# Attention and quantised feed-forward on eight cores: norms by a Heron step in four rounds, the last attended row tile in two banks

## Chip, cores and metric

One Trainium2 chip, all 8 cores, float32 data. The metric is the time on the device, in microseconds, of the slowest core. The cores share nothing during the run: each computes 256 of the 2048 rows of the result.

## What is computed

```
h   = layernorm(x)                       # x: 2048 x 256
q, k, v = h @ w_q + b_q, h @ w_k + b_k, h @ w_v + b_v      # 16 heads of 128
logits  = q k^T / sqrt(128), causal      # row i sees keys 0..i
y   = x + softmax(logits) v @ w_o + b_o
out = y + qdq(layernorm(y)) @ qdq(w_ffn)^T
# qdq: each block of 128 values over (its largest / 448), rounded to fp8 e4m3, and back
```

The key bias drops out of the softmax and isn't loaded.

## The kernel before

Every product of float32 matrices is made of three matmuls on a high and a low part of each operand (L502 to L506), so each result is written to PSUM, copied by ScalarE as the high part and subtracted by VectorE as the low part. Weights and normed rows are split by GpSimd (L443 to L448, L478 to L486).

A core owns rows c, c+8, c+16 and so on, in two row tiles of 128. The 16 heads go in four quads; a quad and a row tile make a unit v of eight. A unit's scores are taken in fills of one 512-column bank (four heads by 128 rows): 5 fills in even units, 13 in odd ones. Keys and values are never built: queries are multiplied with w_k (step u) and scored against the transposed normed rows, and the weighted sum is taken over the normed rows (step V) and multiplied with w_v afterwards (step a). The last column of those rows is 1 in place of a feature, so that the product bank also holds the sums of the exponentials.

The work of each engine is a hand-written string of letters (L117 to L128), one letter per step, and the engine runs them in that order, each step with its own waits on semaphores. The letters: o, transposes of the core's own normed rows; n, statistics of a group of rows (group 0 the core's own, 1 to 4 the quarters of x); d, its square root on ScalarE; l, the norm's factors on VectorE; h, a quarter's normed rows (ScalarE) and their split (GpSimd); x, transposes of a quarter (4 tiles, one column half c); q and u, queries and queries times w_k; S, a score fill; M, running maximum; C, copy of a score bank to logits; t and m, maximum transposed, reduced and spread; B, E, H, L, subtraction of the maximum, exponential, its high and its low part; V, product with the rows; c, the product's high and low part; s and r, the sums copied (ScalarE), transposed (TensorE) and inverted (VectorE); a, attended heads; p, output projection, added to y; e and w, the quantised feed-forward weight; Z, R and D, statistics, quantisation and root of y's row tile r; z and f, its transposes and the feed-forward; W, a weight half split by GpSimd; b, the addition of b_o to y by GpSimd; i, 16 dummy transposes (L692 to L695); j and k, loads of ScalarE's function tables; G, high parts of the first four weight halves; F, the load of w_ffn.

The beginnings and ends of the strings, written out, with unit or quad and fill:

```
TensorE before: o i q0.0 q0.1 u0.0.0 i x0.0 x0.1 u0.1.0 u0.0.1 u0.1.1 x1.0 x1.1 q1.0 S0.0 S0.1 S0.2 x2.0 x2.1
                S0.3 q1.1 S0.4 S1.0 x3.0 x3.1 t0 S1.1 S1.2 m0 S1.3 S1.4 u1.0.0 u1.1.0 S1.5 .. S1.12 V0.0 V0.1
                .. V7.12 z0 r7 f0 a3.1 p3.2 p3.3 z1 f1
TensorE after:  o q0.0 q0.1 u0.0.0 x0.0 u0.1.0 x0.1 u0.0.1 u0.1.1 x1.0 x1.1 q1.0 q1.1 S0.0 S0.1 S0.2 x2.0 x2.1
                S0.3 S0.4 S1.0 t0 S1.1 .. S1.4 m0 S1.5 S1.6 S1.7 x3.0 x3.1 S1.8 u1.0.0 u1.1.0 S1.9 .. S1.12 V0.0 V0.1
                .. V7.12 z0 f0 a3.1 a3.2 r7 p3.2 p3.3 z1 f1
VectorE before: n0 l0 o n1 q0.0 l1 n2 n3 q0.1 u0.0.0 l2 y u0.1.0 u0.0.1 x0.0 x0.1 n4 u0.1.1 x1.0 x1.1 l3 M l4 ..
VectorE after:  n0 l0 o n1 q0.0 l1 n2 q0.1 n3 u0.0.0 x0.0 l2 x0.1 u0.1.0 u0.0.1 y n4 u0.1.1 x1.0 x1.1 l3 q1.0 q1.1 M ..
GpSimd before:  W W W W h W W b h W W h W W h W ..      after:  W W W W h W W h W W h W W h W W b W ..
```

Near 267 us (unit 6 ends, unit 7 begins) TensorE had V6.4 p2.1 p2.2 p2.3 V7.0, and has V6.4 r5 p2.1 p2.2 p2.3 V7.0; r5 stood between two score fills of unit 7. ScalarE had s6 c6.0 c6.1 and has c6.0 s6 E c6.1; at the end it had s7 c7.0 c7.1 z0 a3.1 and has c7.0 c7.1 z0 s7 a3.1 a3.2.

The steps o, q, u, t, r, a, p and w of TensorE take two PSUM banks in turn, in their order (L508): a step may start when the step two places earlier has been read. Score fills take three banks in turn, and a fill waits for the copy of the fill three before it. SP's queue loads, in order: own rows, two halves of w_q, the bias column, two halves of w_k, then x by quarters, b_o, and the later weight halves, each when the half two before it has been split (L420). ScalarE's copies of unit 1 write over the space that x and b_o lie in, so they wait for that quarter's split and transposes, and from the ninth on for step b (L789 to L794).

Places that the prediction names: L899 to L905, norm of the own rows; L910 to L919, of a quarter; L924, the bias column scaled; L461, GpSimd's low part of the first weights; L485, of a quarter's rows; L998, step L; L808 to L813, step s; L637 to L661, a and p; L682 to L689 and L1116 to L1126, f.

Of the kernel before, what the change touches and what calls it, by code (L numbers as in the profile page):

```python
# [13 lines left out]
P = 128  # L14
# [12 lines left out]
GROUPS = KT // GROUP  # L27
SCALE = float(P) ** -0.5
# [9 lines left out]
WARM_MORE = 16  # L38
# [37 lines left out]
def last_fill(v):  # L76
# [4 lines left out]
ALL_PAIRS = [(n, p) for n in range(QUADS) for p in range(2)]  # L81
ALL_GROUPS = [(g, c) for g in range(GROUPS) for c in range(DC)]
# [13 lines left out]
           for kind in kinds for half in range(2)]  # L96
# [3 lines left out]

PE_KINDS = {"i": [(k,) for k in range(2)], "o": [("own",)], "x": ALL_GROUPS, "q": ALL_PAIRS, "u": KEYED, "S": ALL_FILLS, "t": ALL_UNITS, "m": ALL_UNITS,
            "V": ALL_FILLS, "r": ALL_UNITS, "a": ALL_PAIRS, "p": PROJECTED, "w": [("weight",)], "z": ROW_TILES, "f": ROW_TILES}
ACT_KINDS = {"d": [(k,) for k in range(GROUPS + 1)], "G": WEIGHTS[:FIRST_WEIGHTS], "h": [(g,) for g in range(GROUPS)],
             "o": [("own",)], "x": ALL_GROUPS, "q": ALL_PAIRS, "u": KEYED, "s": ALL_UNITS, "C": ALL_FILLS, "E": ALL_FILLS, "H": ALL_FILLS,
             "c": [(v, c) for v in range(UNITS) for c in range(DC)], "a": ALL_PAIRS, "w": [("weight",)], "D": ROW_TILES, "z": ROW_TILES,
             "k": [("root",)], "j": [("exponential",)], "F": [("load",)]}
DVE_KINDS = {"n": [(k,) for k in range(GROUPS + 1)], "l": [(k,) for k in range(GROUPS + 1)], "o": [("own",)], "x": ALL_GROUPS,
# [3 lines left out]
             "a": ALL_PAIRS, "p": PROJECTED, "e": [(k,) for k in range(FP8_STEPS + 1)], "y": [("mask",)], "w": [("weight",)],  # L111
# [41 lines left out]
def attention_ffn(nc, x, x_own, columns, key_no, w_q, w_k_t, w_v, w_v_last, w_o, b_o, w_ffn, out):  # L153
    with ExitStack() as ctx:
# [158 lines left out]
        def end_bank(r):  # L313
            return score[:, r, :]
# [4 lines left out]
        def head_part(part_, n, p):  # L319


            if n < QUADS - 1:
                return part_[:, 2 * p:2 * p + 2, :]
            return part_[:, :, p * P:(p + 1) * P]

        def pieces(n, p):


            if n < QUADS - 1:
                return [(2 * p + i, slice(0, OWN), i * OWN) for i in range(2)]  # L330
            return [(e, slice(p * P, (p + 1) * P), e * P) for e in range(QUAD)]
# [42 lines left out]

        def norm_scratch(k):

            tiles = slice(0, HALVES) if k == 0 else slice(HALVES + GROUP * (k - 1), HALVES + GROUP * k)
            return [t[:, tiles, :] if len(t.shape) == 3 else t[:, tiles] for t in first_norms]
# [56 lines left out]
        def _(pool):  # L435
# [16 lines left out]
            def weight(kind, n, half):  # L452
# [48 lines left out]
        def _(pe):  # L501
# [135 lines left out]
            def attended(n, p):  # L637

                weights_there("v", n)
                units = HALVES * n + (p + 1 if n == QUADS - 1 else HALVES)  # L640
# [9 lines left out]
            def projected(n, k):  # L650
# [3 lines left out]
                split_read("a", n, r if n == QUADS - 1 else 1)  # L654
# [27 lines left out]
            def ffn(r):  # L682

                split_read("w", "weight")
                pe.wait_ge(quant_t_done, r + 1)
                for b in range(DC):
                    rows = yq_t[:, b, r * P:(r + 1) * P]
                    pe.matmul(end_bank(r)[:, b * DM:(b + 1) * DM], rows, wf_t_hi[:, b, :], start=True, stop=False)
                    mm = pe.matmul(end_bank(r)[:, b * DM:(b + 1) * DM], rows, wf_t_lo[:, b, :], start=False, stop=True)  # L689
                mm.then_inc(ffn_done, 1)  # L690

            def warm(_):  # L692

                for _ in range(WARM_MORE):
                    pe.transpose(score[:, 0, 0:P], ident[:, :], ident[:, :])  # L695

            step = {"i": warm, "o": own, "x": transposed, "q": query, "u": keyed_query, "S": scores, "t": top, "m": max_shift,
# [11 lines left out]
        def _(act):  # L709
            def deviation(k):  # L710
                act.wait_ge(var_done, k + 1)
                if k == 0:
                    act.wait_ge(eps_done, 1)
                _, moments, std, *_ = norm_scratch(k)
# [46 lines left out]
            def attended(n, p):  # L761
# [7 lines left out]
                act.activation(dst, shared_bank("a", n, p).rearrange("p (h q) -> p h q", h=dst.shape[1]), ACT.Copy)\  # L769
# [91 lines left out]
        def _(dve):  # L861
# [30 lines left out]
            def norm(k):  # L892
# [3 lines left out]
                _, moments, std, rstd, shift = norm_scratch(k)  # L896
# [12 lines left out]
                first, newton, last = (max_rows[:, i * GROUP:i * GROUP + n] for i in range(3))  # L909
                dve.reciprocal(first, std).then_inc(dve_step, 1)  # L910
                linked[0] += 1
                link(dve.reciprocal(rstd, std))
                link(dve.tensor_tensor(newton, first, rstd, ALU.mult))
                link(dve.scalar_tensor_tensor(newton, moments[:, :, 1], LN_EPS, newton, ALU.add, ALU.mult))
                link(dve.tensor_scalar(newton, newton, -0.5, 1.5, ALU.mult, ALU.add))
# [260 lines left out]
```

## Time and profile before

| | us |
|---|---|
| median of 3 runs | 318.93 (318.26 to 319.3) |
| the profiled execution, its own time | 320.05 |
| its span, slowest core (7) | 318.4 |
| spans of cores 0 to 6 | 314.6, 315.3, 314.5, 311.3, 314.0, 314.2, 316.5 |
| busy: TensorE, VectorE, ScalarE, GpSimd | 293.3 (92%), 227.3 (71%), 171.3 (54%), 86.1 (27%) |

Times in the rows are microseconds from the core's first instruction. A group of equal instructions in a row (x16) runs from the given start for the given time. "Idle before" names what the engine waited for. The granted clock is given as a share of TensorE's full clock: 1.0 is 2.4 GHz, 0.5 is 1.2 GHz.

### The profile page before, as it was taken

What the parts mean: (1) busy time and instruction counts of PE and PEld (TensorE: products, weight loads), DVE (VectorE), ACT (ScalarE), POOL (GpSimd) and SP (SyncE); (2) the same over time, 40 slices, a digit from 0 to 9 for tenths busy, and PEclk for the clock granted to TensorE, in tenths of its full rate; (3) what the DMA queues carried; (4) which work ended last, traced back from release to release, by engine and by line L of the source; (5) the groups of instructions that cost most, each with busy time, mean ns of one, the idle gap of its engine ahead of it and who ended that gap; (6) DMA issues with size and microseconds to landing.
All of it is one profiled execution on the core that took longest, in us unless ns stands there. A gap on an engine that the chain in (4) does not pass through costs nothing.

```text
span 318.4 us, 6386 instructions; the slowest of 8 cores (311.3 to 318.4 us)
## 1 busy us (share of the span) xinstructions
PE 293.3 (92%) x1811; PEld 267.3 (84%) x1811; DVE 227.3 (71%) x501; ACT 171.3 (54%) x325; POOL 86.1 (27%) x86
## 2 busy tenths in 40 slices
PE   7767999899999999999999999999999998998832
PEld 7757988799988899988898899998888997888731
DVE  3588789848998456799447856499686859995263
ACT  3276956645976452479336723397566327663200
POOL 1529979723000007072400066000000080400000
PEclk9797999999999999999999999999999999999675
DMA  5872122313000001122200013000000011000000
GB/s 145 220 156 68 30 75 65 78 57 102 0 0 2 1 3 33 35 66 67 81 21 2 0 36 115 20 1 1 2 0 20 16 37 33 0 3 1 16 2 16
DMA packets 10643, 12.95 MB, mean 41 GB/s; under 512 B 880, under 2 KB 8048, under 8 KB 10608
## 3 DMA queue, kind: packets, MB, share of 16 engines
q1 hardware_dynamic: 10336, 12.27, 14.3%
q8 instruction: 16, 0.26, 0.4%
q10 hardware_dynamic: 272, 0.26, 0.3%
q14 instruction: 19, 0.16, 0.2%
HBM read 12.26 MB, written 0.26 MB: 39 GB/s over the span
## 4 chain that ended last, share of the span: by engine, by line
PE 86%; DVE 6%; issue 4%; ACT 2%; DMA 1%; DVEq 0%; ACTq 0%
PE product L505 32%; PE score L505 31%; PE shared L505 15%; PE max_rows L604 1%; PE shared L593 1%; PE shared L634 1%; DMA y<-x_own 1%; PE score L585 1%; PE score L695 1%; PE product L529 1%; DVE logits L905 1%; ACT c_hi L820 1%; DVE logits L885 1%; DVE y L1023 1%; DVE ht_lo L871 0%
## 5 line engine op out<-in xcount | busy, mean ns | idle before, releaser
L795 ACT ACTIVATE logits<-score 128x512 f32<-128x512 f32 (+1 forms) x72 | 40.8, 573 | 55.1 <-DVE largest L979 43.3
L505 PE MATMUL score<-u_hi,ht_hi 128*128 128x512 f32 (+3 forms) x192 | 66.5, 347 | 1.4 <-ACT logits L795 1.4
L505 PE MATMUL product<-p_hi,h_hi 128*128 128x512 f32 (+3 forms) x192 | 66.0, 344 | 0.4 <-DVE c_lo L871 0.4
L505 PE MATMUL score<-u_lo,ht_hi 128*128 128x512 f32 (+3 forms) x192 | 65.2, 340 | 0.0
L505 PE MATMUL product<-p_lo,h_hi 128*128 128x512 f32 (+3 forms) x192 | 65.2, 339 | 0.0
L505 PE MATMUL score<-u_hi,ht_lo 128*128 128x512 f32 (+3 forms) x192 | 65.1, 340 | 0.0
L505 PE MATMUL product<-p_hi,h_lo 128*128 128x512 f32 (+3 forms) x192 | 65.1, 340 | 0.0
L979 DVE TENSOR_TENSOR largest<-score,largest 128x512 f32<-128x512 f32 (+7 forms) x88 | 45.7, 520 | 20.5 <-PE score L585 9.8
L998 DVE TENSOR_TENSOR p_lo<-logits,p_hi 128x512 fp32r<-128x512 f32 (+1 forms) x72 | 50.0, 711 | 8.1 <-ACT p_hi L806 7.8
L799 ACT ACTIVATE logits<-logits 128x512 f32<-128x512 f32 (+1 forms) x72 | 41.8, 601 | 24.6 <-DVE logits L993 24.5
L993 DVE TENSOR_TENSOR logits<-logits,max_rows 128x512 f32<-128x512 f32 (+3 forms) x96 | 45.9, 522 | 8.0 <-PE max_rows L604 8.0
L806 ACT ACTIVATE p_hi<-logits 128x512 fp32r<-128x512 f32 (+1 forms) x72 | 42.4, 601 | 9.9 <-PE product L505 8.3
L474 POOL TENSOR_TENSOR raw<-raw,base 128x512 f32<-128x512 f32 (+1 forms) x8 | 10.8, 1346 | 133.1 <-PE shared L505 131.7
L505 PEld LDWEIGHTS score<-u_hi,ht_hi 128*128 128x128 f32 x192 | 36.3, 189 | 4.9 <-issue 1.9
L505 PEld LDWEIGHTS product<-p_hi,h_hi 128*128 128x128 f32 x192 | 36.3, 189 | 3.6 <-issue 0.5
L505 PEld LDWEIGHTS score<-u_hi,ht_lo 128*128 128x128 f32 x192 | 36.3, 189 | 3.6
L505 PEld LDWEIGHTS product<-p_hi,h_lo 128*128 128x128 f32 x192 | 36.2, 189 | 3.6
L505 PEld LDWEIGHTS product<-p_lo,h_hi 128*128 128x128 f32 x192 | 36.3, 189 | 3.1
L505 PEld LDWEIGHTS score<-u_lo,ht_hi 128*128 128x128 f32 x192 | 36.4, 189 | 2.8
L1023 DVE SCALAR_TENSOR_TENSOR y<-shared,inverse,y 128x256 f32<-128x256 f32 x32 | 15.4, 483 | 6.1 <-PE shared L505 3.4
L871 DVE TENSOR_TENSOR u_lo<-shared,u_hi 128x512 fp32r<-128x512 f32 x17 | 11.6, 686 | 6.7 <-ACT u_hi L779 6.2
L779 ACT ACTIVATE u_hi<-shared 128x512 fp32r<-128x512 f32 x16 | 9.4, 595 | 12.1 <-PE shared L505 11.3
(141 smaller groups left out, 487.8 us busy)
## 6 DMA issues: line engine op xcount, KB each, us to landing
logits<-x SPq DMA_DIRECT2D x4, 512.0 KB, 5.7
raw<-w_v SPq DMA_DIRECT2D x8, 256.0 KB, 3.8
raw<-w_o SPq DMA_DIRECT2D x8, 256.0 KB, 2.7
raw<-w_q SPq DMA_DIRECT2D x6, 256.0 KB, 3.6
raw<-w_k_t SPq DMA_DIRECT2D x6, 256.0 KB, 2.8
base<-w_v_last SPq DMA_DIRECT2D x4, 256.0 KB, 3.4
logits<-w_q SPq DMA_DIRECT2D x2, 256.0 KB, 5.0
logits<-w_k_t SPq DMA_DIRECT2D x2, 256.0 KB, 5.2
```

Source lines behind the costliest of these rows:

```text
L474: pool.tensor_tensor(src[rows, :], src[rows, :], base[rows, :], ALU.subtract).then_inc(base_taken, 1)
L505: mm = pe.matmul(dst, lhs[a], rhs[b], start=start and i == 0, stop=stop and i == 2)
L529: mm = pe.transpose(product[:, c, i * P:(i + 1) * P], x_rows[:, g * GROUP + i, c * P:(c + 1) * P], ident[:, :])
L779: act.activation(u_hi[:, c, :, 2 * p:2 * p + 2, :], src, ACT.Copy).then_inc(bank_hi_done, 1)
L795: act.activation(logit_cols(v, f), score_bank(v, f)[:, 0:fill_width(v, f)], ACT.Copy).then_inc(copied, 1)
L799: act.activation(logit_cols(v, f), logit_cols(v, f), ACT.Exp).then_inc(exp_done, 1)
L806: act.activation(part(p_hi, v, f), logit_cols(v, f), ACT.Copy).then_inc(hi_done, 1)
L871: return dve.tensor_tensor(dst, src, hi_part.bitcast(F32), ALU.subtract)
L979: dve.tensor_tensor(dst, src, dst, ALU.max).then_inc(max_step, 1)
L993: dve.tensor_tensor(cols, cols, unit_cols(max_rows[:, :], seg), ALU.subtract).then_inc(sub_done, 1)
L998: dve.tensor_tensor(part(p_lo, v, f), logit_cols(v, f), part(p_hi, v, f).bitcast(F32), ALU.subtract)\
L1023: ins = dve.scalar_tensor_tensor(y[:, r, :], shared_bank("p", n, k)[:, i * DM:(i + 1) * DM], inverse[:, 2 * n + r, e:e + 1], y[:, r, :], A ...
```

## The change

- The norm's factor is no longer one over the root with a Newton step. With s the root from ScalarE and w the variance with epsilon, VectorE takes w/s + s, whose reciprocal is half of the wanted factor (a Heron step). For the own rows the missing 2 is put in the scale of the two evictions behind it; for the others it is a multiplication. norm_done now counts two per round.
- Quarters 2 and 3 of x are normed in one round, after both have their statistics (four rounds with the own rows, five before).
- GpSimd's first weight waits until the own rows are normed.
- The 2 x 16 dummy transposes after the start are gone; the 31 at the start stay.
- Of the last quad, the second row tile's attended heads come in two steps of two heads, in two banks; the last totals are copied after c7.0, c7.1 and z0, and wait for c_lo.
- The feed-forward's two column halves go to two banks, each with a count of its own.
- The four strings are new throughout.

```diff
+NORMS = 4
-WARM_MORE = 16
+ATTENDED = [(n, p) for n in range(QUADS - 1) for p in range(2)] + [(QUADS - 1, p) for p in range(3)]
...
-        def end_bank(r):
-            return score[:, r, :]
+        def end_bank(b):
+            return score[:, b, 0:DM]
...
-            return part_[:, :, p * P:(p + 1) * P]
+            if p == 0:
+                return part_[:, :, 0:P]
+            return part_[:, 2 * p - 2:2 * p, P:OWN]
...
-            return [(e, slice(p * P, (p + 1) * P), e * P) for e in range(QUAD)]
+            if p == 0:
+                return [(e, slice(0, P), e * P) for e in range(QUAD)]
+            return [(2 * p - 2 + i, slice(P, OWN), i * P) for i in range(2)]
...
+        def norm_steps(k):
+            return norm_tiles(k, k if k < NORMS - 1 else GROUPS)
...
                 if k < FIRST_WEIGHTS:
+                    if k == 0:
+                        pool.wait_ge(h_done, 1)
                     pool.wait_ge(first_hi_done, k + 1)
...
-                split_read("a", n, r if n == QUADS - 1 else 1)
+                split_read("a", n, 1 if n < QUADS - 1 else max(k - 1, 0))
...
                 pe.wait_ge(quant_t_done, r + 1)
+                need(pe, result_done, r)
                 for b in range(DC):
...
-                mm.then_inc(ffn_done, 1)
+                    pe.matmul(end_bank(b), rows, wf_t_lo[:, b, :], start=False, stop=True).then_inc(ffn_done, 1)
...
-                act.wait_ge(var_done, k + 1)
+                act.wait_ge(var_done, k + 1 if k < NORMS - 1 else GROUPS + 1)
...
-                act.wait_ge(norm_done, g + 1)
+                act.wait_ge(norm_done, 2 * min(g + 1, NORMS - 1))
...
+                if v == UNITS - 1:
+                    act.wait_ge(c_lo_done, DC * UNITS)
                 act.activation(sum_row[:, :], product[:, DC - 1, :], ACT.Copy).then_inc(sum_copied, 1)
...
                     link(dve.reciprocal(rstd, std))
-                    link(dve.tensor_tensor(shift, rstd, rstd, ALU.mult))
-                    link(dve.scalar_tensor_tensor(shift, moments[:, :, 1], LN_EPS, shift, ALU.add, ALU.mult))
-                    link(dve.tensor_scalar(shift, shift, -0.5, 1.5, ALU.mult, ALU.add))
-                    link(dve.tensor_tensor(rstd, rstd, shift, ALU.mult))
+                    link(dve.scalar_tensor_tensor(shift, moments[:, :, 1], LN_EPS, rstd, ALU.add, ALU.mult))
+                    link(dve.tensor_tensor(shift, shift, std, ALU.add))
+                    link(dve.reciprocal(rstd, shift))
...
+                link(dve.reciprocal(first, std))
+                link(dve.scalar_tensor_tensor(twice, moments[:, :, 1], LN_EPS, first, ALU.add, ALU.mult))
+                link(dve.tensor_tensor(twice, twice, std, ALU.add))
+                link(dve.reciprocal(half, twice))
+                dve.tensor_scalar(rstd, half, 2.0, None, ALU.mult).then_inc(norm_done, 1)
+                dve.scalar_tensor_tensor(shift, moments[:, :, 0], -2.0, half, ALU.mult, ALU.mult).then_inc(norm_done, 1)
...
-                dve.wait_ge(ffn_done, r + 1)
                 dve.wait_ge(root_steps[r], ROOT_STEPS)
                 for b in range(DC):
                     k = r * DC + b
+                    dve.wait_ge(ffn_done, k + 1)
```

## Rows read from the trace of the kernel before

**Rows 1.** Span and mean granted clock of each core, the slowest

```profile
core 7: 318.4 us, clock 0.961
```

**Rows 2.** The page's 40 slices, busy and granted clock in tenths

```profile
PE   7767999899999999999999999999999998998832
...
PEclk9797999999999999999999999999999999999675
```

**Rows 3.** Chain of core 7 in order: start us, us, what

```profile
31.74 1.40 PE score L505 x6
...
65.56 3.30 PE product L505 x18
...
274.20 0.46 PE shared L634 x4
...
296.56 5.08 PE shared L505 x24
...
315.81 0.48 DVE y L1121
```

**Rows 4.** Chain of core 6

```profile
32.34 2.19 PE score L505 x6
...
66.66 3.28 PE product L505 x18
...
297.62 2.88 PE shared L505 x24
...
313.96 0.48 DVE y L1121
```

**Rows 5.** Timeline of core 7, VectorE: start us, us, engine, line, operation

```profile
7.30 2.70 DVE L905 TENSOR_SCALAR logits<-y,logits 128x256 f32<-128x256 f32 x2
...
17.52 0.17 DVE L910 RECIPROCAL max_rows<-logits 128x4 f32<-128x4 f32 x1
...
19.26 0.16 DVE L919 SCALAR_TENSOR_TENSOR logits<-logits,max_rows 128x4 f32<-128x4 f32 x1 [0.34 <-DVE logits L918]
...
51.34 3.90 DVE L998 TENSOR_TENSOR p_lo<-logits,p_hi 128x512 fp32r<-128x512 f32 x2
```

**Rows 6.** Timeline of core 7, GpSimd

```profile
7.31 2.54 POOL L461 TENSOR_TENSOR wq_lo<-logits,wq_hi 128x512 fp32r<-128x512 f32 x2 [5.41 <-ACT wq_hi L731]
...
51.28 2.40 POOL L485 TENSOR_TENSOR h_lo<-logits,h_hi 128x1020 fp32r<-128x1020 f32 x1
```

**Rows 7.** Timeline of core 6, VectorE

```profile
7.05 0.73 DVE L905 TENSOR_SCALAR logits<-y,logits 128x256 f32<-128x256 f32 x2
9.43 1.09 DVE L924 TENSOR_SCALAR bq_col<-column 128x16 f32<-128x16 f32 x1 [1.64 <-ACT own_t_hi L735]
...
19.43 1.40 DVE L885 BATCH_NORM_STATS2 logits<-logits 128x6 f32<-128x256 f32 x4 [0.61 <-DMA logits<-x]
```

**Rows 8.** Timeline of core 7, TensorE

```profile
11.03 3.16 PE L695 MATMUL score<-ident 128*128 128x128 f32 x16
```

**Rows 9.** Timeline of core 6, GpSimd

```profile
25.03 0.62 POOL L445 TENSOR_SCALAR wq_hi<-raw 128x512 fp32r<-128x512 f32 x1 [1.96 <-DMA raw<-w_q]
...
27.05 0.62 POOL L445 TENSOR_SCALAR wq_hi<-raw 128x512 fp32r<-128x512 f32 x1
...
58.23 1.55 POOL L447 TENSOR_TENSOR wo_lo<-raw,wo_hi 128x512 fp32r<-128x512 f32 x1
```

**Rows 10.** Chain of core 3

```profile
29.36 1.38 PE score L505 x6
...
61.44 3.28 PE product L505 x18
```

**Rows 11.** Timeline of core 7, ScalarE, the tail

```profile
293.81 0.60 ACT L813 ACTIVATE sum_row<-product 128x512 f32<-128x512 f32 x1 [3.73 <-PE product L505]
...
313.32 0.39 ACT L834 ACTIVATE u_hi<-score 128x256 fp32r<-128x256 f32 x1 [4.36 <-PE score L679]
```

**Rows 12.** Groups by shape, VectorE: count, busy us, mean ns

```profile
L998 DVE TENSOR_TENSOR p_lo<-logits,p_hi 128x256 fp32r<-128x256 f32 x8 | 3.7, 464 | 0.6 <-ACT p_hi L806 0.6
```

More of the change, by code:

```diff
@@ L98 @@
 FIRST_WEIGHTS = 4
[L101 to L103 removed]
+PE_KINDS = {"o": [("own",)], "x": ALL_GROUPS, "q": ALL_PAIRS, "u": KEYED, "S": ALL_FILLS, "t": ALL_UNITS, "m": ALL_UNITS,
+            "V": ALL_FILLS, "r": ALL_UNITS, "a": ATTENDED, "p": PROJECTED, "w": [("weight",)], "z": ROW_TILES, "f": ROW_TILES}
+ACT_KINDS = {"d": [(k,) for k in range(NORMS)], "G": WEIGHTS[:FIRST_WEIGHTS], "h": [(g,) for g in range(GROUPS)],
              "o": [("own",)], "x": ALL_GROUPS, "q": ALL_PAIRS, "u": KEYED, "s": ALL_UNITS, "C": ALL_FILLS, "E": ALL_FILLS, "H": ALL_FILLS,
[L105 removed]
+             "c": [(v, c) for v in range(UNITS) for c in range(DC)], "a": ATTENDED, "w": [("weight",)], "D": ROW_TILES, "z": ROW_TILES,
              "k": [("root",)], "j": [("exponential",)], "F": [("load",)]}
[L107 removed]
+DVE_KINDS = {"n": [(k,) for k in range(GROUPS + 1)], "l": [(k,) for k in range(NORMS)], "o": [("own",)], "x": ALL_GROUPS,
              "q": ALL_PAIRS, "u": KEYED,
@@ L110 @@
              "L": ALL_FILLS, "c": [(v, c) for v in range(UNITS) for c in range(DC)], "r": ALL_UNITS,
-             "a": ALL_PAIRS, "p": PROJECTED, "e": [(k,) for k in range(FP8_STEPS + 1)], "y": [("mask",)], "w": [("weight",)],
+             "a": ATTENDED, "p": PROJECTED, "e": [(k,) for k in range(FP8_STEPS + 1)], "y": [("mask",)], "w": [("weight",)],
              "Z": [(r, k) for r in range(HALVES) for k in range(ROW_STEPS)],
@@ L373, in norm_rows, with norm_tiles @@
             return x_rows[:, GROUP * (k - 1):GROUP * k, :]
+        def norm_tiles(first, last):
+            tiles = slice(0, HALVES) if first == 0 else slice(HALVES + GROUP * (first - 1), HALVES + GROUP * last)
+            return [t[:, tiles, :] if len(t.shape) == 3 else t[:, tiles] for t in first_norms]
         def norm_scratch(k):
-            tiles = slice(0, HALVES) if k == 0 else slice(HALVES + GROUP * (k - 1), HALVES + GROUP * k)
-            return [t[:, tiles, :] if len(t.shape) == 3 else t[:, tiles] for t in first_norms]
+            return norm_tiles(k, k)
+        def norm_steps(k):
+            return norm_tiles(k, k if k < NORMS - 1 else GROUPS)
         @block.sync
@@ L639, in attended @@
                 weights_there("v", n)
-                units = HALVES * n + (p + 1 if n == QUADS - 1 else HALVES)
+                units = UNITS - 1 if (n, p) == (QUADS - 1, 0) else HALVES * (n + 1)
                 pe.wait_ge(c_lo_done, DC * units)
@@ L685, in ffn @@
                 pe.wait_ge(quant_t_done, r + 1)
+                need(pe, result_done, r)
                 for b in range(DC):
                     rows = yq_t[:, b, r * P:(r + 1) * P]
-                    pe.matmul(end_bank(r)[:, b * DM:(b + 1) * DM], rows, wf_t_hi[:, b, :], start=True, stop=False)
-                    mm = pe.matmul(end_bank(r)[:, b * DM:(b + 1) * DM], rows, wf_t_lo[:, b, :], start=False, stop=True)
-                mm.then_inc(ffn_done, 1)
[L692 to L697, printed above, removed]
+                    pe.matmul(end_bank(b), rows, wf_t_hi[:, b, :], start=True, stop=False)
+                    pe.matmul(end_bank(b), rows, wf_t_lo[:, b, :], start=False, stop=True).then_inc(ffn_done, 1)
+            step = {"o": own, "x": transposed, "q": query, "u": keyed_query, "S": scores, "t": top, "m": max_shift,
                     "V": weighted, "r": sums, "a": attended, "p": projected, "w": ffn_weight,
@@ L907, in norm @@
                     return
[L909 to L915, printed above, removed]
-                dve.tensor_tensor(last, newton, rstd, ALU.mult).then_inc(dve_step, 1)
-                linked[0] += 1
-                link(dve.tensor_tensor(rstd, newton, rstd, ALU.mult))
-                dve.scalar_tensor_tensor(shift, moments[:, :, 0], -1.0, last, ALU.mult, ALU.mult).then_inc(norm_done, 1)
+                first, twice, half = (max_rows[:, i * 2 * GROUP:i * 2 * GROUP + n] for i in range(3))
+                link(dve.reciprocal(first, std))
[4 more added lines that the diff above has]
+                dve.scalar_tensor_tensor(shift, moments[:, :, 0], -2.0, half, ALU.mult, ALU.mult).then_inc(norm_done, 1)
             def own(_):
@@ L948, in attended @@
                 dst = head_part(head_lo, n, p)
-                rest(dst, shared_bank("a", n, p).rearrange("p (h q) -> p h q", h=dst.shape[1]), head_part(head_hi, n, p))\
+                src = shared_bank("a", n, p)[:, 0:dst.shape[1] * dst.shape[2]]
+                rest(dst, src.rearrange("p (h q) -> p h q", h=dst.shape[1]), head_part(head_hi, n, p))\
                     .then_inc(bank_read, 1)
```

37 lines of the change are left out of this document (19 added, 18 removed).

## The prediction, made before the changed kernel was run

> **What bounds the kernel now.** I first read the spans of the cores: the profiled execution took 320.05 us, its slowest core 7 318.4 us [rows 1], so 1.65 us lie around the span. Its own time is 1.12 us above the median of the runs, 318.93; the sum below is made against 320.05 and then moved down by 1.12. Then the busy tenths [rows 2]: TensorE stands at nine from the fifth slice on, but for eights near 57, 267 and from 288 us and the end, so work saved on another engine between 65 and 260 us is worth nothing. What can move is the opening, one short stall near 267 us, and the tail. The chains of core 7 and core 6 [rows 3, 4] give the anchor. From the first product matmul (step V of unit 0) to the last y, core 6 needs 313.96+0.48-66.66 = 247.8 us and core 7 315.81+0.48-65.56 = 250.7. The 2.9 between them stands in one place: the 24 matmuls of the last attended step take 5.08 us at 296.56 on core 7 and 2.88 at 297.62 on core 6 (0.21 against 0.12 us each), the rest in the matmuls behind them. The granted clock had fallen to its lower level on core 7. So a core's end is the time of its first product plus 247.8, plus 2.9 if the clock falls in the tail, plus 2.1 for the last store and the end. Core 6 would have ended at 316.5, a time of 318.2, close to the lowest run.
>
> **The opening, part by part.** (1) Own norm. Five linked steps of about 0.27 us become four: -0.27. The two tensor_scalars over y take 2.70 us on core 7 because they overlap GpSimd's two subtractions of 2.54 [rows 5, 6]; on core 6, where they start ahead of GpSimd, 0.73 [rows 7]. The new wait puts GpSimd behind them on every core: -1.97 on core 7, 0 on core 6. Own rows are ready at about 7.7 instead of 10.0. Queued behind the wait on GpSimd: first q splits (now 7.8 to 10.3), k splits, all later ones.
>
> (2) What is late next: with GpSimd now busy from 7.8 to 10.3, VectorE's small bias step (L924) falls into it, as it does on core 6, where a 128x16 tensor_scalar takes 1.09 us [rows 7]. own_t_lo then ends at 10.9 and the first query starts at 11.1, as on core 6, instead of 14.0 on core 7, where the last dummy ends at 14.19 [rows 8]: -2.9. By the distances of core 6, the dummies stood ahead of that query for about 0.9 of the 2.9.
> The Trainium skill, "SBUF — State Buffer", section "SBUF: two separate sides", has the port pair of VectorE and GpSimd as an exclusive lock held for a whole instruction; by it the wait only moves the collision from the large operation to the small one, which rows 7 bear out with 1.09 us.
>
> (3) Without dummies TensorE idles from 8.4 to 11.1. In [rows 2] the granted clock is at 0.7 in the second and the fourth slice even with dummies. At the lower level the 24 query matmuls take 5.1 instead of 2.9 (0.21 or 0.12 each, as above), of which 1.1 (the first 12) lie on the path; at the other end nothing.
>
> (4) Rows. A norm of a group costs 19.26+0.16-17.52 = 1.9 us on VectorE [rows 5]; the new one has four dependent steps and two at the end, some 1.3: -0.6 for groups 0 and 1, and groups 2 and 3 share one: -2.5. In all -3.7 us of VectorE, which the opening keeps busiest, and one root less on ScalarE. The merged norm waits for the last quarter's rows too, and behind it on ScalarE stand the table load, both q evictions and both row passes; I have them end at about 35.5, and TensorE asks for them at 37.5, after three score fills. But the third quarter of x can't be had early: on core 6 VectorE waits for its transfer until 19.43 [rows 7], and q weights of quad 1 land at 25.03 [rows 9]. SP's queue is untouched, so from there on the gain shrinks: statistics of that group -0.5 to -1, its successor norm and row pass about -2, transposes of group 1 at about 27.
>
> (5) Then the order: q(1,1) now stands ahead of the first scores, so the first score (31.74 on core 7, 32.34 on core 6) comes no earlier: with group 1 transposed at 27.8 or, on core 6, the q splits done at 29.1 (two halves of 2.0 from 25.03 [rows 9]) and 12+12 matmuls of 2.9 to 5.1 us behind that I get 30.7 to 34.2, and take 32.4 for the worst cores, since the late transfers decide there. From the first score to the first product TensorE needs 61.44-29.36 = 32.1 us on core 3, which is nearly without a stall [rows 10]; less q(1,1), 12 matmuls of 0.12, that is 30.6. First product: 63.0, between 61.3 and 64.8. On core 7 it stood at 65.56, so **-2.6**: first score +0.7, q(1,1) -1.5, and -1.8 for the stall that core 7 has over core 3. That stall comes from VectorE's two subtractions of 3.90 us at 51.34 beside GpSimd's row split of 51.28 [rows 5, 6]; in the new order the row split is over by about 50 and these subtractions stand three to four us later. If it stays, 1.9 come back.
>
> **The saturated stretch.** The product, score and weight work is the same. Orders differ throughout; VectorE has 71% of the span busy and ScalarE 54%, so a feasible order exists; I price it at nothing, bounded by -1.5 (all the idle time near 267) and +3.8 (a second stall like rows 5's). Near 267 r(5) is moved into the hole that TensorE spends waiting for y and c_lo, and c_hi(0) goes ahead of the totals: its four transposes, 0.46 [rows 3], hidden and 0.15 of waiting, **-0.6**.
>
> **The tail.** After the last product ScalarE copies the totals first, 0.49 net ahead of c_hi [rows 11]: they go behind: -0.49. The last attended step: then 512 columns on ScalarE (0.60) and 512 on VectorE (0.69 as other 512-column operations there) before p(3,2) may start; in halves the last one costs 0.39 [rows 11] and 0.43 to 0.46 [rows 12]: -0.47. It is no more than that: p(3,2) takes the bank behind r(7), so it still waits for the second half's read, and r(7), four transposes, is hidden under that wait. The last ffn: VectorE starts on the first column half while TensorE does the second, two matmuls of 0.21: -0.4, as y's second operation (315.81) [rows 3] then follows 0.4 earlier. A norm step less in the way: -0.05. The two added waits cost nothing: the totals wait for c_lo, behind them stand only the attended evictions, which come 1.5 later; the ffn's wait for the first row's result, done 15 us before. Together **-1.4**; bounds -1.0 and -1.8.
>
> The sum: 320.05-2.6-0.6-1.4 = 315.4; less 1.12: **314.2 us**.
>
> **Rivals.** *Clock.* No dummies, a longer empty hole before the last attended step (r(7) left it), so the lower level holds from 11 to the first scores on all cores, and a tail at the lower level is met on one core in each execution. For it: core 7's tail; against: core 6 kept the full level behind a similar hole [rows 4]. First product 64.8, tail fall always: 64.8+247.8-2.0+2.9+2.1+1.65 = 317.3. Chance 0.20. The Trainium skill's "TensorE: Matmul & The Clock Gate", Part 1, says that the throttled state is the default and activity lifts it; rule and [rows 2] together speak against removing the dummies.
>
> *Gain hidden by something else:* VectorE's and GpSimd's collision over the p subtractions stays (+1.9), and one stall of some 2 us appears in the saturated stretch: 314.2+3.9 = 318.1 to 319. Chance 0.12.
>
> *Slower:* one mechanism, the residual step b. It now stands on GpSimd behind the o splits, and ScalarE's ninth copy of unit 1 waits for it, and through it the twelfth score fill, then everything. On core 6 the o splits end at 58.23+1.55 = 59.8 [rows 9]; not advanced, b would end at 61.1, while TensorE wants that copy by 60.6. Each us later is a us lost; from 64 on the gain of the opening is gone, and from about 69 the kernel is slower by over 0.3%; at 70, 320.5. For it: GpSimd's chain depends on transfers that come no earlier; against: it has lost b and starts its rows earlier. Chance 0.05. A change without effect (the wait on GpSimd never waits) is excluded on core 7.
>
> **Numbers.** The forecast's case has 0.63: 311.5 to 316.3. The range reaches over the clock rival and part of the hidden one: 311.3 to 318.1. 0.3% of 318.93 is 0.96 us, about what a measurement of this kernel can tell. Faster (under 317.97): 0.63+0.17 of the clock rival+0.04 = 0.84; same 0.10; slower 0.06.
>
> **What the profile will show.** Right: L905's pair at 0.7 us on every core and own transposes by 8; L924 near 1.0; first queries at 11.1; first products at 61 to 64 and within 3 us of each other; no 3.9 us pair of p subtractions; c_hi directly behind the last product; 0.4 less between last score matmul and last y. Wrong: first products at 65 or later, a wait of TensorE on a ninth copy of unit 1, or idle slices between 70 and 260.

## The result, and the profile after

Over 20 runs each the changed kernel takes 320.06 us (median; 318.73 to 323.18), the kernel before 318.52 (316.82 to 320.49): a ratio of 1.0046, 95% interval 1.0024 to 1.0067. Forecast were 314.2 us, 311.3 to 318.1; it is 0.5% slower instead. The profiled execution took 320.19 us. Spans of cores 0 to 3, the clock beside them (cores 4 to 7: 315.0 to 317.7 us):

```profile
core 0: 314.6 us, clock 0.976
core 1: 318.6 us, clock 0.966
core 2: 316.9 us, clock 0.961
core 3: 315.3 us, clock 0.970
```

The page's slices of the slowest core, 1, beside [rows 2]: without dummies the clock is lower in the third slice (5 for 9) and the fifth (8 for 9). From 16 to 24 us it is 0.76 on the mean of the eight cores, before 0.96. The dip of busy time that stood near 267 us is now in the slice from 271 us.

```profile
PE   7465999999999999989999999999999999899832
...
PEclk9957899999999999999999999999999999999995
```

To find where the time went I followed each step of TensorE's order through the timeline of every core. Four instants cut a run into opening, saturated stretch and tail: first score fill S0.0, first product fill V0.0, last product fill of unit 7, V7.12, and p(3,2). V0.0 and V7.12 begin with these rows, core 3 before, then after:

```profile
61.28 0.47 PE L505 MATMUL product<-p_hi,h_hi 128*128 128x512 f32 x1
...
288.29 0.31 PE L505 MATMUL product<-p_hi,h_hi 128*128 128x256 f32 x1
```

```profile
63.26 0.47 PE L520 MATMUL product<-p_hi,h_hi 128*128 128x512 f32 x1
...
294.01 0.31 PE L520 MATMUL product<-p_hi,h_hi 128*128 128x256 f32 x1
```

Means over the cores:

| | before | after |
|---|---|---|
| first query | 12.1 | 11.6 |
| S0.0 | 30.8 | 31.9 |
| V0.0 (slowest core) | 63.9 (66.5) | 63.8 (66.5) |
| V0.0 to V7.12 | 227.0 | 230.7 |
| V7.12 to p(3,2), clock at its full level | 8.8 | 7.4 |
| p(3,2) to the end, clock at its full level | 14.2 | 13.9 |

The row from V0.0 to V7.12 is steady: 227.0 or 227.1 on all eight cores before, 230.2 to 231.0 after. Opening -0.1, stretch +3.6 (3.7 on core 3), tail -1.4 and -0.3: +1.8 us on a core at the full clock, inside the interval of the measured +1.5 (0.8 to 2.1). The slowest core decides, and where the clock fell ahead of p(3,2), on cores 0 and 7 before and on 2, 5 and 6 after, it cost 2.9 us in the execution before (core 7: 11.0 for 8.8, and 10.4 for 9.7 behind it) and 1.6 in this one (8.4 for 7.4, 10.4 for 9.8).

**Opening.** VectorE of core 3, to be held against [rows 5, 7]:

```profile
6.79 0.74 DVE L919 TENSOR_SCALAR logits<-y,logits 128x256 f32<-128x256 f32 x2
9.17 1.09 DVE L934 TENSOR_SCALAR bq_col<-column 128x16 f32<-128x16 f32 x1 [1.64 <-ACT own_t_hi L745]
...
14.57 0.17 DVE L924 RECIPROCAL max_rows<-logits 128x4 f32<-128x4 f32 x1
...
15.78 0.15 DVE L929 SCALAR_TENSOR_TENSOR logits<-logits,max_rows 128x4 f32<-128x4 f32 x1
```

The pair over y takes 0.73 or 0.74 on every core, the bias step 1.03 to 1.09 beside GpSimd on six cores, a group's norm 15.78+0.15-14.57 = 1.36. That is as forecast. On cores 4 and 5 the bias step starts only at 11.5, beside no GpSimd step, and the first query comes at 13.1 and 13.0 instead of about 11.1. VectorE of core 4:

```profile
11.55 0.17 DVE L934 TENSOR_SCALAR bq_col<-column 128x16 f32<-128x16 f32 x1 [4.10 <-ACT own_t_hi L745]
```

But what TensorE of core 1 waits for from 14 to 66 us is this:

```profile
PE product L544 <- ACT logits L733: 3.3, 2, 2.8
PE shared L520 <- POOL wq_lo L459: 1.8, 1, 1.8
PE shared L520 <- DVE u_lo L885: 1.5, 1, 1.5
```

And GpSimd there:

```profile
25.68 0.62 POOL L457 TENSOR_SCALAR wq_hi<-raw 128x512 fp32r<-128x512 f32 x1 [2.69 <-DMA raw<-w_q]
```

Quad 1's w_q is split from 25.4 to 25.7 on cores 1, 4 and 5, whose first scores come at 34.8, 33.1 and 33.0, and from 22.1 to 22.8 on the others, whose scores start at 29.9 to 31.5. On core 1 the split waits for its own transfer; on 4 and 5 it stands behind the row split of a quarter of x that landed 2.3 us later than on core 3 (statistics from 14.4 instead of 12.1). Late transfers set the first score. Then VectorE and GpSimd of core 3:

```profile
55.76 4.82 DVE L1009 TENSOR_TENSOR p_lo<-logits,p_hi 128x512 fp32r<-128x512 f32 x4
```

```profile
53.45 1.74 POOL L507 TENSOR_TENSOR y<-y,logits 128x512 f32<-128x512 f32 x1
55.16 0.62 POOL L457 TENSOR_SCALAR wq_hi<-raw 128x512 fp32r<-128x512 f32 x1
55.93 1.66 POOL L459 TENSOR_TENSOR wq_lo<-raw,wq_hi 128x512 fp32r<-128x512 f32 x1
57.56 1.06 POOL L457 TENSOR_SCALAR wq_hi<-raw 128x512 fp32r<-128x512 f32 x1
```

Four p subtractions of usually 0.6 each take 4.82, beside the splits for quad 2.

**Saturated stretch.** TensorE's waits of core 3 from 63 to 300 us (in all, times, longest):

```profile
PE shared L520 <- DVE y L1034: 1.7, 2, 1.1
PE score L704 <- ACT u_hi L848: 1.4, 1, 1.4
PE shared L520 <- DVE inverse L1021: 0.6, 1, 0.6
PE shared L520 <- DVE head_lo L949: 0.4, 1, 0.4
```

Only the first, third and fourth lie in the stretch; the 1.4 belong to the tail. Step by step against before the 3.7 of this core are: 1.1 at q(2,1) (137 us), 0.4 at u(2,1,0) (144 us), 0.2 at p(2,1) to p(2,3), the rest in pieces of 0.1 to 0.35. The waits that the profile names there are for VectorE. VectorE from 66 to 290 us on core 3 (count, busy us, mean ns, idle before):

```profile
L1009 DVE TENSOR_TENSOR p_lo<-logits,p_hi 128x512 fp32r<-128x512 f32 (+1 forms) x67 | 49.4, 750 | 17.2 <-ACT p_hi L817 17.1
```

The same 67 instructions before:

```profile
L998 DVE TENSOR_TENSOR p_lo<-logits,p_hi 128x512 fp32r<-128x512 f32 (+1 forms) x67 | 43.5, 665 | 8.1 <-ACT p_hi L806 7.8
```

In the changed kernel 15 of the 67 run beside a step of GpSimd and take 1.10 us each, the other 52 take 0.65; before, 4 run beside one. One place of it, VectorE and GpSimd:

```profile
141.18 2.38 DVE L1009 TENSOR_TENSOR p_lo<-logits,p_hi 128x512 fp32r<-128x512 f32 x2
143.49 0.86 DVE L949 SCALAR_TENSOR_TENSOR head_lo<-shared,bq_col,head_hi 128x256 fp32r<-128x256 f32 x2
144.27 0.68 DVE L885 TENSOR_TENSOR u_lo<-shared,u_hi 128x512 fp32r<-128x512 f32 x1
144.87 1.27 DVE L1004 TENSOR_TENSOR logits<-logits,max_rows 128x512 f32<-128x512 f32 x2
...
151.89 4.42 DVE L1009 TENSOR_TENSOR p_lo<-logits,p_hi 128x512 fp32r<-128x512 f32 x4
```

```profile
141.29 1.72 POOL L459 TENSOR_TENSOR wq_lo<-raw,wq_hi 128x512 fp32r<-128x512 f32 x1
142.99 1.06 POOL L457 TENSOR_SCALAR wq_hi<-raw 128x512 fp32r<-128x512 f32 x1
144.19 1.29 POOL L459 TENSOR_TENSOR wq_lo<-raw,wq_hi 128x512 fp32r<-128x512 f32 x1
```

head_lo, for which TensorE waits at 144 us, stands behind two subtractions that take twice their time.

**Tail.** ScalarE of core 0, beside [rows 11]: c_hi ahead of the totals, and halves of 0.38 where one of 512 columns stood.

```profile
294.42 1.09 ACT L834 ACTIVATE c_hi<-product 128x512 fp32r<-128x512 f32 x2 [6.89 <-PE product L520]
...
296.51 0.60 ACT L827 ACTIVATE sum_row<-product 128x512 f32<-128x512 f32 x1 [0.72 <-DVE c_lo L885]
298.40 0.38 ACT L780 ACTIVATE head_hi<-shared 128x256 fp32r<-128x256 f32 x1 [1.29 <-PE shared L520]
```

### The profile page after: what moved, and what is told of

Its sections match the earlier page's. It is cut to its first block, busy times and chain, and to the rows that moved or that the text cites. A ratio compares the mean times of both kernels' runs of the same rounds, so it can differ in the third digit from the quotient of the medians.

```text
span 318.6 us, 6309 instructions; the slowest of 8 cores (314.6 to 318.6 us)
## 1 busy us (share of the span) xinstructions
PE 289.6 (91%) x1779; PEld 261.9 (82%) x1779; DVE 229.9 (72%) x487; ACT 172.5 (54%) x325; POOL 88.7 (28%) x86
## 4 chain that ended last, share of the span: by engine, by line
PE 75%; DVE 8%; DMA 7%; issue 6%; ACT 2%; POOL 1%; SPq 1%; DVEq 0%; ACTq 0%; POOLq 0%
PE score L520 31%; PE product L520 27%; PE shared L520 12%; DMA raw<-w_q 3%; DVE y L1034 2%; DMA logits<-w_q 2%; DMA logits<-x 2%; PE shared L608 1%; DVE logits L1004 1%; PE max_rows L619 1%; DVE p_lo L1009 1%; PE score L600 1%; PE shared L649 1%; PE product L544 1%; POOL wq_lo L459 0%
## 5 line engine op out<-in xcount | busy, mean ns | idle before, releaser
L1009 DVE TENSOR_TENSOR p_lo<-logits,p_hi 128x512 fp32r<-128x512 f32 (+1 forms) x72 | 54.9, 778 | 17.2 <-ACT p_hi L817 17.1
L1004 DVE TENSOR_TENSOR logits<-logits,max_rows 128x512 f32<-128x512 f32 (+3 forms) x96 | 45.7, 522 | 4.6 <-PE max_rows L619 4.6
L885 DVE TENSOR_TENSOR c_lo<-product,c_hi 128x512 fp32r<-128x512 f32 x16 | 10.7, 681 | 10.0 <-ACT c_hi L834 9.9
L834 ACT ACTIVATE c_hi<-product 128x512 fp32r<-128x512 f32 x16 | 9.3, 595 | 15.8 <-PE product L520 15.7
```

Of the source, the lines that this page charges most:

```text
L834: act.activation(c_hi[:, c, :, v % 2 * P:(v % 2 + 1) * P], product[:, c, :].rearrange("p (h q) -> p h q", h=QUAD), ACT.Copy).then_inc(c_hi ...
L885: return dve.tensor_tensor(dst, src, hi_part.bitcast(F32), ALU.subtract)
L1004: dve.tensor_tensor(cols, cols, unit_cols(max_rows[:, :], seg), ALU.subtract).then_inc(sub_done, 1)
L1009: dve.tensor_tensor(part(p_lo, v, f), logit_cols(v, f), part(p_hi, v, f).bitcast(F32), ALU.subtract)\
```

## The experiments

Ratios are to the kernel before on the same chip, with 95% intervals; other columns are means over cores of the profiled execution, us. e9 and e10 leave a part of the computation out. The first two columns scatter by up to 0.9 between executions of the same opening, the third by 0.1, but where a range stands.

| run | S0.0 | V0.0 | to V7.12 | ratio |
|---|---|---|---|---|
| e1_old_middle | 31.8 | 63.7 | 227.3 | 0.9944 (0.9918-0.9969) |
| e2_new_middle | 31.7 | 64.7 | 229.6-230.2 | 1.0085 (1.0055-1.0115) |
| e3_tail_only | 31.4 | 64.5 | 227.0 | 0.9955 (0.9938-0.9972) |
| e4_tail_and_wait | 31.0 | 63.8 | 227.1 | 0.9954 (0.9930-0.9979) |
| e5_one_swap | 32.1 | 64.0 | 230.1-230.8 | 1.0035 (1.0010-1.0059) |
| e6_three_moves | 32.3 | 64.2 | 232.0-233.7 | 1.0116 (1.0078-1.0155) |
| e7_no_dummies | 30.8 | 63.9 | 227.1 | 0.9977 (0.9951-1.0002) |
| e8_dummies_back | 32.2 | 64.0 | 227.3 | 0.9921 (0.9895-0.9946) |
| e9_new_less_gpsimd | 31.2 | 62.0 | 227.6-227.9 | 0.9943 (0.9911-0.9975) |
| e10_old_less_gpsimd | 31.5 | 62.5 | 227.3 | 0.9893 (0.9859-0.9926) |
| e11_queries_later | 28.9 | 64.6 | 227.3 | 0.9985 (0.9955-1.0016) |
| e12_half_new | 31.5 | 63.4 | 229.9-230.2 | 1.0018 (0.9997-1.0038) |
| e13_wq_late | 31.9 | 62.7 | 227.3 | 0.9907 (0.9873-0.9941) |
| e14_wo_late | 31.9 | 62.6 | 227.3-227.5 | 0.9909 (0.9871-0.9947) |
| e15_wo_late_bare | 32.3 | 63.0 | 227.3 | 0.9867 (0.9827-0.9907) |

**Which part costs: the order.** Behind V0.0, and behind V7.12, both orders have done the same steps on each engine, so their middles can be exchanged.

```diff
-PE_ORDER, ACT_ORDER, DVE_ORDER = new
+PE_ORDER  = new[:40] + old[42:224] + new[222:]
+ACT_ORDER = new[:57] + old[58:295] + new[294:]
+DVE_ORDER = new[:64] + old[65:358] + new[357:]
```

> The changed kernel, but between the first product matmuls and the last of unit 7 every engine has the order of the kernel before; opening (four norm rounds, Heron step, no dummies, GpSimd's wait) and tail stay changed. Theory 1 (the new order of the saturated stretch is what costs): the stretch from V0.0 to V7.12 on TensorE falls from 231 to 227 us on every core, the time from 320.1 to 316.4. Rival (opening, missing dummies or the changed state of the queues behind it slow the stretch): stretch 231, time 320.

> The kernel before, but with the changed kernel's order between the first product matmuls and the last of unit 7; opening and tail are those of before. Theory 1: stretch V0.0 to V7.12 rises from 227 to 230.7, the time from 318.5 to 322.2. Rival: stretch 227, time 318.5.

The stretch goes with the order, in both directions: 230.7 to 227.3 and 227.0 to about 230. The changed kernel with the old middle is 1.0% faster than with its own, and faster than the kernel before.

**The tail alone.** The kernel before with three parts of the change and the tail of its order (e3), then with one wait more (e4):

```diff
+ATTENDED = [(n, p) for n in range(QUADS - 1) for p in range(2)] + [(QUADS - 1, p) for p in range(3)]
...
+                if v == UNITS - 1:
+                    act.wait_ge(c_lo_done, DC * UNITS)
...
+                    dve.wait_ge(ffn_done, k + 1)
...
+                    if k == 0:
+                        pool.wait_ge(h_done, 1)
```

> The kernel before with the changed tail alone: last row tile of the attended step in two banks, totals behind c_hi, ffn in two banks by column half. Theory 1: stretch 227 as before, from V7.12 to p(3,2) 7.4 instead of 8.8 us, time 1.4 below before: 317.1. Rival (gain of the tail is eaten behind p(3,2) or by the clock): within 0.3 of before, 318.5.

> As e3_tail_only, and GpSimd's first w_q split waits for the own rows; norms, dummies and order of the opening are those of before. The own rows' pair takes 0.73 us on every core. Theory 1 (transfers of the third quarter of x and of w_q decide the first score, so an earlier first query brings nothing): first product as before, at most 66.5 on the slowest core, time 317.1. Rival (cores whose own rows were late, 2 and 7 among them, get the lead through to the first product): first product of the slowest core at 65, time 315.6.

The tail brings 0.45%, 1.4 us, as predicted: -1.1 from V7.12 to p(3,2), which reads 7.7 and not 7.4, and -0.3 behind it. (From V0.0 to p(3,2) e1 and e3 need the same 234.7 us; e1 has 0.3 more of it ahead of V7.12.) GpSimd's wait adds nothing to it that these intervals can show (0.9955, 0.9954), nor does the whole changed opening: e1 has 0.9944.

**Mending single waits.** A number behind a letter counts the steps of that letter from 0: p2 is p(0,2), q5 is q(2,1), B27 the subtraction of fill 27.

```diff
-DVE: p2 L25 B26 B27 p3 c4 c5
+DVE: p2 L25 B26 p3 B27 c4 c5
```

> The changed kernel with one step of VectorE moved: the subtraction of the maxima B27 (two instructions of 1.28 us) stands behind the reads of p(0,3) again, as before the change, instead of ahead of them. Theory 1 (q(2,1) waits 1.11 us because these two instructions stand ahead of the read that frees its bank): the wait falls to 0.1 or less, the stretch V0.0 to V7.12 from 230.8 to 229.7 us, the time by 1.1, to a ratio of 1.001 against before where the changed kernel has 1.0046. Rival (the bank would be late anyway, or exponentials of B27 are late next): stretch 230.5 or more, ratio 1.004.

e6 has this swap and two more moves:

```diff
-DVE: q4 L26 B29 L27 L28 q5 u8
+DVE: q4 L26 B29 q5 L27 L28 u8
-PE:  S67 S68 a4 S69 S70 S71 a5 t7 V54 V55 m7 p8 V56 V57 V58 r5 p9
+PE:  S67 r5 S68 a4 S69 S70 S71 a5 t7 V54 V55 m7 p8 V56 V57 V58 p9
```

VectorE's part of r(5) moves with it, from ahead of p9 to ahead of a4.

> As e5_one_swap, and two more moves: VectorE's part of q(2,1) stands ahead of the two subtractions of p (L27, L28) instead of behind them, and r(5) stands behind S66/S67 of unit 7, ahead of a(2,0), instead of directly ahead of p(2,1). Theory 1: u(2,1,0) no longer waits 0.35 to 0.67 us for head_lo (-0.4), and the block r(5), p(2,1), p(2,2), p(2,3) loses the two waits on a bank behind r(5) of which 0.2 was new (-0.2): stretch 229.1 us, ratio 0.999. Rival (each move puts another wait in its place): stretch 229.7 as in e5, ratio 1.001.

Theory 1 missed here as to size. The waits of core 3 with one swap, then with three moves:

```profile
PE shared L520 <- DVE y L1034: 1.1, 2, 0.6
...
PE shared L520 <- DVE head_lo L949: 0.4, 1, 0.4
PE product L520 <- DVE c_lo L885: 0.2, 1, 0.2
```

```profile
PE shared L520 <- DVE y L1034: 2.3, 2, 1.8
...
PE shared L520 <- DVE u_lo L885: 0.7, 1, 0.7
```

The wait at q(2,1) halves to 0.5, but V3.0 behind it now follows 0.4 later (0.2 of it a wait for c_lo) and u(2,1,0) waits 0.1 more: the rival. Three moves lengthen the stretch by 2.3 us more: p(2,3) alone waits 1.8. I read this as VectorE being late there as a whole, so that whatever goes ahead delays another step.

**Why it is late.**

```diff
+                if k >= WEIGHT_NO["q", 2, 0]:
+                    src, hi, lo = (t[:, 0:8] for t in (src, hi, lo))
                 split(src, hi, lo, weight_hi_done, weight_split, k - FIRST_WEIGHTS)
...
+                    cols = slice(0, COLS if n == 0 else 8)
```

> The changed kernel with GpSimd's splits of the weights cut down to 8 of their 512 columns from the third quarter of w_q on (most of those parts of the weights are left as they were, so this part of the computation is left out); all instructions and waits stay. In the changed kernel 15 subtractions of p on core 3 took 8.5 us more than their usual 0.61 each because a split of GpSimd runs beside them; before, 5 took 1.9 more. Theory 1a (the new order lays VectorE's subtractions of p onto GpSimd's splits, and the waits of TensorE are that delay): the slow ones after 63 us go, and the stretch V0.0 to V7.12 falls from 230.8 to 228.0 us or less. Theory 1b (the order alone is tighter, whatever GpSimd does): stretch 230 or more.

> e1_old_middle with the same cut in GpSimd's splits (the same part of the computation left out). Theory 1a and 1b alike: the stretch stays near 227.3 us, at most 0.5 less, as only 3 subtractions of p are slow in it there. Rival (weights that arrive late bound both orders): 225.5 or less.

With the new order the stretch falls by 3.0 us, to 227.6-227.9; with the old one it stays at 227.3. Of the 3.6 us 3.0 thus need the new order and GpSimd's work together; the order by itself is worth 0.3 to 0.6. VectorE of core 3 in e9, the same line and stretch:

```profile
L1012 DVE TENSOR_TENSOR p_lo<-logits,p_hi 128x512 fp32r<-128x512 f32 (+1 forms) x67 | 43.2, 658 | 17.8 <-ACT p_hi L820 17.7
```

Busy time is back at 43.2. The idle of 17.8 us for ScalarE's p_hi, which the old order keeps near 8, stays, and so costs TensorE next to nothing. The cut also shortens GpSimd's own steps and lets transfers start earlier; core 3 shows no wait of TensorE on a weight in this stretch in either trace, so I put the gain down to VectorE. The changed kernel with all its work left in and GpSimd's splits of this stretch only moved in time was not run.

> The changed kernel with its own order up to p(0,3) and unit 3's first product, and the order of the kernel before from there to the last product of unit 7. Theory 1, by where the two traces part: 1.6 us of the 3.7 have arisen by p(0,3), 1.1 at q(2,1), 1.0 behind. If q(2,1)'s wait comes from the order ahead of it, stretch 229.5 to 229.8 and ratio 1.001; if from the order behind it, stretch 228.5 and ratio 0.998. Rival (the loss is spread over the later units, and the traces part only by chance): 230.5.

```diff
+PE_ORDER  = new[:96] + old[98:224] + new[222:]
+ACT_ORDER = new[:135] + old[136:295] + new[294:]
+DVE_ORDER = new[:151] + old[152:358] + new[357:]
```

The wait at q(2,1) stays though the old order begins there. TensorE of core 3:

```profile
137.44 0.35 PE L520 MATMUL shared<-own_t_hi,wq_hi 128*128 128x256 f32 x1 [1.12 <-DVE y L1034]
```

So it comes from the order ahead of it. Of the 3.0 us that this version still loses 0.3 stand at r(4), as in e1, and 2.7 are made by q(2,1): the expected size.

**The opening: dummies.** e7 takes i0 and i1 (32 transposes) out of e4, e8 puts them into e1.

```diff
-PE: o0 i0 q0 q1 u0 i1 x0
+PE: o0 q0 q1 u0 x0
```

> e4_tail_and_wait without the 32 dummy transposes of the opening, nothing else. Theory 1 (the dummies lie in time in which TensorE waits, and the granted clock is at full level again before the first scores either way): first product at 63.8 on the mean of the cores as in e4, ratio 0.995 against before. Rival (without them the clock stays at its lower level through the first queries and transposes): first product 1 to 2 us later, ratio 0.999 to 1.002.

> e1_old_middle (changed opening and tail, old middle) with the 32 dummy transposes put back where they were. Theory 1: same time as e1, ratio 0.994, first product at 63.7 on the mean. Rival (the missing dummies cost clock, so that the gain of the earlier first query was lost there): first product 1 us or more earlier, ratio 0.991.

**The opening: queries and transfers.**

```diff
-PE: x3 q2 q3 S0 S1 S2 x4
+PE: x3 S0 S1 S2 q2 q3 x4
```

> e8_dummies_back with the queries q(1,0) and q(1,1) moved behind the first three score fills on TensorE, ScalarE and VectorE. Theory 2 (the transfer of the second quarter of w_q, which lands between 22.1 and 25.7 us on the cores of the changed kernel, reaches the first product only through these queries): first score at 29.0 to 30.5 on all cores instead of 29.7 to 33.8, first product 1.0 to 1.5 earlier on the mean (62.7), ratio 0.989. Rival (rows of the later groups and ScalarE's copies bound the stretch from the first score to the first product anyway): first score earlier, first product at 64 as before, ratio 0.992.

The first score comes 3.3 us earlier than in e8, at 28.9, and the first product no earlier at all, at 64.6; the ratio is worse than e8's. From one to the other it takes 35.7 us instead of 31.8. TensorE of core 4 waits 1.9 us for u_lo just ahead of the first score and 0.8 us for ScalarE's copy at the thirteenth fill of unit 1. The 24 matmuls of the two queries, 2.9 us at the full clock, stand between the scores instead. Theory 2 is out: an early first score alone is worth nothing.

**The opening: where GpSimd's splits lie.** e13 adds the wait to e8; e14 puts it at w_o and moves b; e15 is e14 without dummies.

```diff
                 pool.wait_ge(raw_loaded[at % RAWS], 16 * (at // RAWS + 1))
+                if (kind, n, half) == ("q", 2, 0):
+                    pool.wait_ge(pv_done, 1)
```

```diff
-POOL: h3 W10 W11 b0 W12
+POOL: h3 b0 W10 W11 W12
+                if (kind, n, half) == ("o", 0, 0):
+                    pool.wait_ge(pv_done, 1)
```

> e8_dummies_back with one more wait: GpSimd starts quad 2's w_q splits, needed at 135 us, only when the first product is done (they lay at 54.6 to 60 us, beside four p subtractions of VectorE). Theory 3 (their place holds the first product back): from the first score to the first product 31.0 us instead of 31.9 on the mean, ratio 0.989. Rival (the subtractions were hidden behind TensorE's scores): 31.9, ratio 0.992.

> e8_dummies_back with the residual step b ahead of quad 0's w_o splits, and these, needed only for p(0,0) at 124 us, and all splits behind them only when the first product is done. Theory 3: no p subtraction over 1 us behind the last row split, and no wait of the thirteenth fill of unit 1 (0.2 to 1.2 us before) for ScalarE's copy, as b ends near 50 instead of 55: from the first score to the first product 30.8 us, ratio 0.987. Rival: the three pairs of splits now meet the p subtractions of units 0 and 1 behind the first product, the stretch V0.0 to V7.12 grows from 227.3 to 228.3, ratio 0.991.

> e14_wo_late without the 32 dummy transposes. Theory: dummies are worth 0.2%, as in the two pairs before (0.9977 against 0.9954, 0.9944 against 0.9921): ratio 0.002 above e14's. Rival (they are worth nothing and the two pairs were chance): the same ratio as e14.

VectorE of core 0, e8 and then e13:

```profile
53.91 4.71 DVE L1015 TENSOR_TENSOR p_lo<-logits,p_hi 128x512 fp32r<-128x512 f32 x4
```

```profile
54.72 2.22 DVE L1017 TENSOR_TENSOR p_lo<-logits,p_hi 128x512 fp32r<-128x512 f32 x4
```

All work is left in, and the four subtractions take 2.22 instead of 4.71. From S0.0 to V0.0 it is 30.8 us (e13) and 30.7 (e14, e15) against 31.8 in e8: theory 3 holds, and the splits met nothing new behind V0.0, since the stretch stays at 227.3 to 227.5. The time follows less surely: 0.9907 and 0.9909 where 0.989 and 0.987 were expected, and e8's 0.9921 lies inside both intervals. In e8 the thirteenth fill of unit 1 waits 0.2 to 1.2 us on every core for ScalarE's copy; in e13 and e14 it waits on none, so e14's earlier b was not needed for that.

**Dummies again.** Without them the ratio was 0.23 points higher twice (e7 against e4, e1 against e8) and 0.42 lower the third time, on one chip (e15 against e14). Their effect stays open; it is below what these pairs can tell. Below the kernel before are also e1, e3 and e4; the fastest that leave nothing out are e8, e13, e14 and e15, and e15, at 0.9867, is 1.8% below the changed kernel's 1.0046.

## Why the prediction was wrong

- **The step that failed: "The saturated stretch ... I price it at nothing".** It measured +3.6 us, against a bound of +3.8 that I had written down. I argued that a feasible order exists because VectorE is busy 71% of the span. That says nothing about this order, nor about where GpSimd's splits fall in it, and [rows 5] had shown what such a meeting costs. What came in its place: 15 p subtractions of core 3 beside GpSimd instead of 4, and with GpSimd's splits cut down (e9) 3.0 of the 3.6 us are gone. What is seen in one stage should have been a rival with a chance of its own for the next: all of VectorE's p subtractions are of that kind.
- **"r(5) is moved into the hole": -0.6, measured +0.2 (core 3).** r(5) takes one of the two shared banks, so p(2,2) now waits 0.6 for its inverse and p(2,3) 0.6 for a y read: from the start of r(5) to V7.0 it is 0.35+1.58+1.56+0.78 = 4.27 us on core 3, before 0.71+1.70+1.30 = 3.71 for the three, and 0.35 for r(5) elsewhere. A hole of TensorE behind a busy bank is no room for a step that needs a bank.
- **The opening, -2.6, measured -0.1.** With the traces of e2 and e3, which have the old opening, and of e1, e5 and e6, which have the new one, the first product comes at 64.4 and 63.9: 0.4 apart. Own rows and norms came as computed, bias step and first query on six cores. Two things failed. I anchored at core 7, whose own rows were late; but core 6, with an early query, had the latest first product of all [rows 4]. And "less q(1,1) ... that is 30.6" from first score to first product was 31.9: the stall of [rows 5] did not go, since the w_q splits take the row split's place. I had named it ("if it stays, 1.9 come back"); e13 and e14 give 1.0 and 1.2 of it back. A first product at 66.5 on core 1 is also one of the signs of being wrong that I had listed.
- **First score "30.7 to 34.2", taken 32.4:** 29.9 to 34.8, mean 31.9, so both ends lie outside. Transfers decide, as said.
- **The tail, -1.4:** right in size, shown by e3, though not in its terms. Up to p(3,2) I had -0.96, and it was -1.1 in e3 and -1.4 here; behind it I had -0.45, and it was -0.3, so that the sum was met in part by luck.
- **Rivals.** *Clock*: the clock did fall between 16 and 24 us, but the missing dummies had no effect on the first product that the scatter lets through (63.9 and 63.8 in e7 and e4, 63.7 and 64.0 in e1 and e8); the fall in the tail met three cores and cost 1.6 rather than 2.9. Its 317.3 also lacks the 1.12 that my own sum takes off: 316.1, inside the forecast's own case. (My own sum comes to 314.3 rather than 314.2.) *Hidden*: its mechanisms are the ones that came, larger than priced. *Slower, by b*: the thirteenth fill of unit 1 does wait 0.2 to 1.3 us for ScalarE's copy, but not because of b. In e13 b stands where it did and runs as late as 56.3 to 57.6 (core 3), and no core waits there; what went are the w_q splits beside the p subtractions. The kernel became slower elsewhere.

The Trainium skill, "SBUF — State Buffer", section "SBUF: two separate sides", ties the exclusive port pair to VectorE operations in a two-port mode or "with two SBUF inputs", the latter against GpSimd operations that read SBUF. The rows above agree: the p subtraction has both inputs in SBUF and goes from 0.6 to 1.2 us, while L1004, L949 and L885, which read a PSUM tile, keep 0.64, 0.43 and 0.68 in the same microseconds. The bias step, with one input and that in SBUF, is slowed too: 1.09 beside GpSimd and 0.17 alone. GpSimd pays as well: a cast of 0.62 takes 1.06.

## What to carry to other kernels

An order is a fit between queues. When another order comes with a change, don't price it by shares of busy time: list the instructions that slow down beside another engine (here one line of VectorE), see where that other engine's steps fall in the new order, and multiply. Work of GpSimd with much slack can be held back by a wait until its partner is not on the path: here that took 1.0 us off the opening, though the times of e8 and e13 do not differ beyond their intervals. And take the gain of an opening from the core that ends last, not from the one that has the fault.

## What had not been expected of the hardware

The first product scatters by 5 us between the cores of one execution (61.3 to 66.5 before), while the 227 us behind it agree within 0.1. Four subtractions beside alternating GpSimd steps took 4.8 us instead of 2.2, and GpSimd's cast among them 1.06 instead of 0.62, its subtractions 1.66 instead of 1.29: both engines lose. The clock fell ahead of p(3,2) on two cores before, three after, one in e6, six in e3 and two in e14, with the same orders of work ahead of it on all cores of a run; what picks the cores is open.
